# Biases of a two-layer graph attention move from matmuls into evictions

**Profile.** How to read it: one execution, slowest core, us unless ns; L and a number is a source line. 1 busy time by engine, 2 the same in 40 slices (tenths; PEclk the granted TensorE clock), 3 DMA queues, 4 the chain that set the end, 5 groups by cost and what they waited for, 6 DMA issues and landing times. The chain is left out here.

```text
span 2427.4 us, 46360 instructions
## 1 busy us (share of the span) xinstructions
PE 2130.9 (88%) x12226; PEld 1717.2 (71%) x12226; DVE 1938.7 (80%) x6669; ACT 1398.5 (58%) x3397; POOL 1432.2 (59%) x1510
## 2 busy tenths in 40 slices
PE   4999998999999998899999997667799999985553
PEld 4888887888888887788888786444477777762221
DVE  7999998999999998777777777788556665668997
ACT  4776776777777777566666564444333333324443
POOL 7888876887544443666666661434444444426886
PEclk9999999999999999899999999777799999995555
DMA  7665664665655544455555553688555555546674
GB/s 198 178 189 173 197 191 136 190 184 182 192 190 188 184 156 141 147 172 169 174 176 172 158 176 120 215 248 254 170 166 167 167 166 166 166 137 178 204 204 121
DMA packets 303029, 428.59 MB, mean 177 GB/s; under 512 B 47428, under 2 KB 204240, under 8 KB 302768
## 3 DMA queue, kind: packets, MB, share of 16 engines
q1 hardware_dynamic: 262768, 335.62, 44.2%
q0 software_dynamic: 40000, 90.00, 13.3%
HBM read 244.82 MB, written 182.53 MB: 176 GB/s over the span
## 5 line engine op out<-in xcount | busy, mean ns | idle before, releaser
L641 ACT ACTIVATE d_x<-d_x,d_rs 128x256 f32<-128x256 f32 x784 | 407.8, 600 | 93.6 <-DVE d_rs L845 93.6
L1347 PE MATMUL bank<-w_qs,e_inT 128*128 128x512 f32 (+1 forms) x1800 | 435.6, 383 | 0.0
L456 POOL TENSOR_TENSOR d_x<-d_x,b_all 128x1024 f32<-128x1024 f32 x98 | 241.2, 2461 | 201.0 <-DMA d_x<-in_x 199.9
L1410 PE MATMUL bank<-e_rhs,e_eq 128*128 128x260 f32 x400 | 205.9, 611 | 169.6 <-DVE e_z L1157 112.2
L1347 PE MATMUL bank<-w_kv,e_inT 128*128 128x512 f32 x1200 | 347.8, 425 | 0.0
L1212 PE MATMUL bank<-d_x1T,w_qs 128*128 128x512 f32 x1176 | 347.2, 441 | 0.0
L1233 PE MATMUL bank<-w_qs,d_hT 128*128 128x256 f32 x2352 | 346.4, 298 | 0.0
L1347 PEld LDWEIGHTS bank<-w_qs,e_inT 128*128 128x128 f32 x1800 | 308.3, 191 | 41.2
L1233 PEld LDWEIGHTS bank<-w_qs,d_hT 128*128 128x128 f32 x2352 | 311.2, 194 | 2.9 <-issue 0.8
L743 ACT ACTIVATE e_sv<-bank 128x256 f32<-128x256 f32 x200 | 77.2, 386 | 395.6 <-PE bank L1347 395.6
L1014 DVE TENSOR_TENSOR e_inT<-bank,e_inT 128x512 fp32r<-128x512 f32 x200 | 137.8, 689 | 209.2 <-ACT e_inT L707 205.0
(11 more groups left out here) (171 smaller groups left out, 4833.8 us busy)
## 6 DMA issues: line engine op xcount, KB each, us to landing
self_val<-e_sv SPq DMA_DIRECT2D x200, 256.0 KB, 2.6
c_in<-self_val SPq DMA_DIRECT2D x200, 256.0 KB, 3.7
d_x<-in_x SPq DMA_DIRECT2D x98, 512.0 KB
out<-d_x SPq DMA_DIRECT2D x97, 512.0 KB, 3.3
e_row<-in_dst_rows SPq DMA_DIRECT2D x300, 64.0 KB, 4.4
e_attr<-in_attr SPq DMA_DIRECT2D x100, 128.0 KB
z_table<-c_in SPq DMA_DIRECT2D x100, 128.0 KB, 4.6
z_table<-e_z SPq DMA_DIRECT2D x100, 128.0 KB
```

Source lines behind the costliest of these rows:

```text
L456: nc.gpsimd.tensor_tensor(v, v, b0_all[:, None, :].to_broadcast([P, J, D]), ALU.add).then_inc(x_biased, 1)
L641: last = nc.scalar.activation(v, v, ACT.Identity, bias=d_rs[:, 1, which, j:j + 1], scale=d_rs[:, 0, which, j:j + 1])
L1347: last = nc.tensor.matmul(out_, cols(e_inT[:, t % 2, d, :], first + kk), w[:, p, kk, col:col + width], start=False, stop=(d, p, kk) == (HI ...
L1410: nc.tensor.matmul(TOT_BANK[t % TB][:, 0:CW], e_eq[:, t % EB, :], e_rhs[:, t % EB, :], start=True, stop=True).then_inc(c_tot, 1)
```

**Starting point.**

- time, median of 3: 2422.67 us (2417.59 to 2426.64)
- profiled execution: time, span: 2429.17 us, 2427.4 us
- TensorE, VectorE, ScalarE, GpSimd busy: 88%, 80%, 58%, 59% of the span
- attention pass of layer 0: about 980 to 1482 us
- attention pass of layer 1: about 1738 to 2173 us
- ScalarE eviction of a 128x256 half bank (L743, L746): 0.39 us, 0.38 us
- VectorE addition with a 128x256 half bank (L1057, L1060): 0.42 us, 0.42 us
- VectorE idle per tile before L1014, layer 1: 1.71 us

**Reference program.**

```python
q = x @ Wq + bq;  k = x @ Wk + bk;  v = x @ Wv + bv
e = edge_attr @ We + be
alpha = einsum(q[dst], k[src] + e) / sqrt(C)      # softmax over the edges of one dst
msg = (v[src] + e) * softmax(alpha)
out = segment_sum(msg, dst) + x @ Ws + bs
...
x = layernorm(x + out_of_layer_2)
```

**Patch.** The bias matmul of key/value goes, that of query/self keeps only the query's half. Layer 0's edge product gets a bias matmul (`bias_mm[:, 1, 0:D]`); layer 1's edge bias is added when VectorE evicts the edge rows. The self rows are evicted by VectorE with an addition: of a constant row in layer 0, of the residual rows in layer 1, to which GpSimd has added the constant before. These constants (self + value - key bias; key + edge bias) are loaded and summed once, in the first pass. ScalarE keeps the eviction of layer 0's edge rows alone. A bias matmul now stands behind the first matmul of its product.

```diff
+            def bias_sums():                                  # GpSimd, first pass, o == 50
+                raw = early(e_sv, 0, 4)
+                pool.wait_ge(sums_in, 16 * 7)
+                step = chain(pool, sums_step, 0, SUM_STEPS)
+                for l in range(2):
+                    step(nc.gpsimd.tensor_tensor(own_all[:, l, :], own_all[:, l, :], raw[:, 2 * l, :], ALU.add))
+                    step(nc.gpsimd.tensor_tensor(own_all[:, l, :], own_all[:, l, :], raw[:, 2 * l + 1, :], ALU.subtract))
+                for l in (1,):
+                    step(nc.gpsimd.tensor_tensor(k_all[:, 0, :], k_all[:, 0, :], raw[:, 2 * l + 1, :], ALU.add))
...
+                def res_rows(t):                              # GpSimd, layer 1, behind gather_rows(t + 3)
+                    pool.wait_ge(res_in[b], landed(t))
+                    nc.gpsimd.tensor_tensor(e_res[:, b, :], e_res[:, b, :], own_all[:, 1, :], ALU.add).then_inc(res_biased, 1)
...
                 for t in range(-3, TILES):                    # ScalarE
-                    if t >= 0:
-                        b, u = t % EB, l * TILES + t
-                        act.wait_ge(a_qs, u + 1)
-                        if t >= EB:
-                            act.wait_ge(sv_out[b], landed(u - EB))
-                        nc.scalar.activation(e_sv[:, b, 0:D], QS_BANK[t % 2][:, D:2 * D], ACT.Copy).then_inc(qs_out, 1)
-                        act.wait_ge(a_e, u + 1)
-                        reused(act, v_sum, u, 2)
+                    if t >= 0 and l == 0:
+                        act.wait_ge(a_e, t + 1)
+                        reused(act, v_sum, t, 2)
                         nc.scalar.activation(e_edge[:, t % 2, :], AE_BANK[t % 2][:, D:2 * D], ACT.Copy).then_inc(e_out, 1)
...
+                def own_rows(t):                              # VectorE
+                    dve.wait_ge(a_qs, u + 1)
+                    if t >= EB:
+                        dve.wait_ge(sv_out[b], landed(u - EB))
+                    if l:
+                        dve.wait_ge(res_biased, t + 1)
+                    own = e_res[:, b, :] if l else own_all[:, 0, :]
+                    nc.vector.tensor_tensor(e_sv[:, b, 0:D], QS_BANK[t % 2][:, D:2 * D], own, ALU.add).then_inc(qs_out, 1)
+                    if l:
+                        dve.wait_ge(a_e, u + 1)
+                        reused(dve, v_sum, u, 2)
+                        nc.vector.tensor_tensor(e_edge[:, t % 2, :], AE_BANK[t % 2][:, D:2 * D], k_all[:, 0, :], ALU.add).then_inc(e_out, 1)
...
-                    if l:                                     # in scores(t)
-                        dve.wait_ge(res_in[b], landed(t))
-                        nc.vector.tensor_tensor(e_sv[:, b, 0:D], e_sv[:, b, 0:D], e_res[:, b, :], ALU.add).then_inc(res_added, 1)
...
                 for t in range(-4, TILES):
+                    own_rows(t)
                     rows_low(t + 1)
...
                 def project(t, out_, bias, w, col, first):    # TensorE
-                    nc.tensor.matmul(out_, ones_bf[:, 0:P], bias, start=True, stop=False)
...
+                        if n == 0 and bias is not None:
+                            nc.tensor.matmul(out_[:, 0:D], ones_bf[:, 0:P], bias, start=False, stop=False)
...
-                    project(t, QS_BANK[q][:, :], bias_mm[:, 2 * l, :], w_qs[l], 0, 2).then_inc(a_qs, 1)
+                    project(t, QS_BANK[q][:, :], bias_mm[:, 2 * l, 0:D], w_qs[l], 0, 2).then_inc(a_qs, 1)
+                    if l == 0:
+                        nc.tensor.matmul(AE_BANK[q][:, D:2 * D], ones_bf[:, 0:P], bias_mm[:, 1, 0:D], start=True, stop=False)
...
-                    project(t, KV_BANK[q][:, :], bias_mm[:, 2 * l + 1, :], w_kv[l], 0, 0).then_inc(a_kv, 1)
+                    project(t, KV_BANK[q][:, :], None, w_kv[l], 0, 0).then_inc(a_kv, 1)
```

**Predicted.** TensorE was taken to bind the first pass, and VectorE's low parts to hold up the second's query product. 2422.7 - 13 (first pass) - 5 (second) + 1 (sums) gave about 2405 us, 2391 to 2419 holding it 8 times in 10.

**Effect.** New time over old: 1.0069, so slower.

The changed kernel takes 2439.31 us (10 runs, 2429.49 to 2449.61), the kernel before 2421.10 us (10 runs, 2413.89 to 2429.20): a ratio of 1.0069, 95% interval 1.0052 to 1.0085. It is slower by 0.7%, 18 us.

What follows compares the result with a forecast made beforehand.

Steps and rivals of the forecast that it cites:

- TensorE binds layer 0's pass, and the products lose 0.22 us per tile there: First attention pass: matmuls follow without a gap; bias changes take 0.22 us less per tile, 22 us over 100 tiles.
- Of these 22 us, 13 arrive: First pass: own-row addition, about 0.42 us, moves low parts from 0.6 us early to about TensorE's request; 13 us counted.
- The step that failed: First pass, VectorE: own-row addition of about 0.42 us ahead of the low parts, which were 0.6 us early.
- The strongest way to the other side: First pass: addition delays low parts 0.42 us beyond their room, 0.2 us a tile lost, 2440 us; slower by over 0.5%: 0.07.
- In layer 1 removing the key/value bias gives nothing: Second pass: query product waits for VectorE's low parts, so the key/value bias is already half hidden; removing it gives nothing.
- The halved query bias gives 5 us in layer 1: Second pass: only this bias lies on the loop, 0.11 us, less perhaps half for a longer fp32 weight load: 5 us.
- the 0.05 us that the forecast left per tile: Second pass: what remains of the halved query bias's 0.11 us after perhaps half goes to the longer fp32 weight load.
- The sums made once cost 0 to 3 us: Seven loads and five additions that make the constants, done once: 0 to 3 us, entered as +1 in the sum.

**Why the prediction was wrong.**

**The main cause.** The changed kernel loses its time to a collision of VectorE with GpSimd in layer 0's attention pass. For each tile of 128 edges GpSimd makes two gathers and then adds the node bias to the gathered rows (128x512, 1.30 us). VectorE makes, in this order, the own-row addition (the change put it there: it evicts a node's own rows from a bank and adds a constant), the low fp32r parts that TensorE's query product waits for, the row factors (minus mean times inverse deviation, 128x2), the scores, and the moments of the rows to which GpSimd has added the bias. The row factors are a tiny multiplication of two SBUF tensors. It takes 0.16 us; where it meets GpSimd's addition it ends only after that addition, mostly after 1.5 to 2 us. That happens in 59 of 100 tiles after the change and in 6 before. With only that multiplication rewritten to one SBUF tensor and a per-partition scalar (the one-input form), the changed kernel takes 2408.0 us instead of 2439.3, and 0.9945 (0.9921 to 0.9969) of the kernel before. The same rewriting in the kernel before gives 1.0000 (0.9987 to 1.0013). And the kernel before with its factors delayed by a VectorE reduction of about 0.42 us whose result nobody reads, nothing else changed, has 46 long multiplications and takes 2441.5 us; with the one-input form as well, 2426.6.

**What the trace has of it, and the notes.** In the changed kernel's timeline one multiplication runs from 1200.08 to 1201.90 us and the addition ends at 1201.88; all 59 long ones end 0.01 to 0.03 us behind an addition. Multiplications that start during GpSimd's first gather take 0.16 us. The addition itself stays at 1.26 to 1.31 us: VectorE alone pays. The Trainium skill, SBUF — State Buffer, section "Who interferes with whom", says that a VectorE instruction with two SBUF inputs contends with a GpSimd instruction that reads SBUF, since its second input comes through a read interface that both share. The ends just behind the addition's, and the one-input form's 0.22 us at most, agree. The Trainium skill, SBUF — State Buffer, section "SBUF: two separate sides", says that whichever of the two starts first holds the shared ports for its whole instruction and the other waits. Here the multiplication's record starts 0.50 us ahead of the addition's and waits all the same, so by the records the order does not hold; the profile's spans of GpSimd are rough.

**Why the change brings them together.** The own-row addition (0.39 us) now stands on VectorE between the moments and the low parts, and the factors come after these. In undisturbed tiles the multiplication started 0.33 us (median) ahead of GpSimd's second gather before, 0.17 us after. A long one starts 0.31 us or more behind the start of that gather. And VectorE has less room to recover: its waits for GpSimd's addition before the moments have a median of 1.03 us in the kernel before and of 0.74 us in the changed kernel with the one-input form. After a long multiplication the moments begin 1.4 us (median) behind the addition instead of 0.03. That this delay pushes the next multiplication back into the addition is a reading of the marks below, not tested by itself. Marked tile by tile (# is over 0.5 us):

```
before   .#......................#.#............#.................................#...#......................
changed  #........#...##########.#.#...#........###.############.###.############.....##########...###.....#.
```

Before, each stays alone; after, they come in runs of up to 12. Both parts count: with the own-row addition moved behind the factors the distance is 0.33 us again, but VectorE's waits stay at 0.72 us and runs of up to 12 remain (34 in all, 2431.7 us); with these rows evicted by ScalarE, in a plain copy without their constant, VectorE's order is that of before, its waits are 1.03 us again and 12 long multiplications remain, no two in a row (2407.9 us).

**What one costs.** The changed kernel's pass is 520.1 us with 59 of them and 486.4 us with the one-input form: 33.7 / 59 = 0.57 us each. It is no constant: in the kernel before with delayed factors it is (510.9 - 494.9) / 46 = 0.35 us. The scores, 1.4 us of work that fitted under GpSimd's addition, run behind it; then come moments, own rows and low parts, and TensorE waits for these.

**Step by step.**

- *TensorE binds layer 0's pass, and the products lose 0.22 us per tile there.* Right, nearly to the size: the fastest tile takes 4.74 us after and 4.94 before, 0.20 less.
- *Of these 22 us, 13 arrive, since the own-row addition moves the low parts to about the moment TensorE asks for them.* A saving arrives only without the collision: with the one-input form in both kernels the pass is 486.4 us after and 495.3 before, 8.9 us less. Against the kernel before as it was (499.4 us) it is just the forecast 13.0, in part by luck, since 4.1 of these come from that kernel's own few collisions. In the changed kernel as it is, the pass is 20.7 us longer.
- *The step that failed* stands under this one: the own-row addition was charged its own 0.42 us, against 0.6 us by which the low parts were early, and nothing else. The prediction had no term for what stands behind the addition on VectorE; it took these instructions to last as long as before. Shifted against GpSimd, one of them, the row factors, took about ten times its time in 59 of 100 tiles, and this cost 33.7 us of the pass in place of the forecast saving. The kernel before had this on show: a median of 161 ns and a maximum of 2054 ns on one line.
- *The strongest way to the other side: the addition delays the low parts by its whole 0.42 us beyond their room, 2440 us.* The time came out, the reason did not: with the addition in the same place and the collision gone the kernel takes 2408.0 us.
- *In layer 1 removing the key/value bias gives nothing.* Right: the time became waiting, TensorE's weight load waits 0.72 us (median) for the low parts instead of 0.51.
- *The halved query bias gives 5 us in layer 1.* Wrong: the pass takes 434.4 us after 434.8. From the load that ends the wait to the edge product, the query product takes 1.61 us before and 1.62 after (medians over the pass; single tiles lie between 1.61 and 1.63 in both). The term that failed here is the 0.05 us that the forecast left per tile. The first load after the wait is now the fp32 one, 0.19 us instead of 0.10, and that the half matmul's saving went into it is an inference; no run took it apart.
- *The sums made once cost 0 to 3 us.* Nothing against it: layer 0's transposes begin at 978.2 instead of 977.5 us, and at 976.6 to 983.4 us in all the profiled executions.

What stays open: why the multiplication is caught up to 0.7 us ahead of the addition's recorded start.

**What to carry to other kernels.**

Before moving work between engines, look at the minimum, median and maximum of each instruction that follows on the engine that gains work: a line with two durations may be colliding with another engine, and a shift of a fraction of a microsecond can make the rare one the rule. A tiny VectorE instruction on two SBUF tensors beside a GpSimd operation on SBUF is worth trying in a form with one tensor and a per-partition scalar: here that was worth nothing in the kernel that hardly collided and 31 us in the one that did. Idle time ahead of a wait is room only if neither the moved work nor what stands behind it can collide or lose its overlap.

**What the runs showed of the hardware that was not expected.**

- The two-input multiplication is caught although the profile still shows GpSimd in the second gather, ahead of the addition. Starts up to 0.30 us into that gather took 0.16 us; from 0.31 us on they waited for the rest of the gather and for the whole addition, up to 2.05 us in all. This line runs through all five profiled executions that have the two-input form. Starts in the first gather, up to 0.99 us into it, took 0.16 us.
- In the changed kernel a long multiplication was followed by a long one 46 times of 59, a short one by a long one 12 times of 40. Tiles with a long one take 5.45 us (median), the others 4.77. Counts come from one profiled execution each.
- Half a bias matmul less behind a wait, 256 of 512 columns and moved behind the first matmul, did not shorten layer 1's query product: 1.61 us before, 1.62 after.
